# Looked-up ids sent to the partitions by TensorE, and three gathers without an addition behind them

**Trace summary.** One profiled execution on the slowest core, in us unless ns is written; L12 is line 12 of the kernel. 1 busy time (PEld: TensorE's weight loads), 2 busy tenths in 40 slices (PEclk: granted clock), 3 DMA queues, 4 the chain that ended last, 5 costly groups with the idle time before them and its releaser, 6 DMA issues.

```text
span 195.5 us, 3960 instructions; the slowest of 8 cores (192.4 to 195.5 us)
## 1 busy us (share of the span) xinstructions
PE 188.4 (96%) x1474; PEld 119.4 (61%) x1474; DVE 130.3 (67%) x126; ACT 24.3 (12%) x50; POOL 96.2 (49%) x133
## 2 busy tenths in 40 slices
PE   6899699999999999999999999999999999999995
PEld 5686467555665556655556665556665555678682
DVE  0397709679777797777797778798777789760000
ACT  3375501000000000100000000100001000010032
POOL 2888988888888888888988600000000000000000
PEclk9999969999999999999999999999999999999999
DMA  3899804223954665574443313333222000000000
GB/s 67 206 199 239 251 22 127 65 88 83 380 153 112 232 213 145 151 278 127 127 132 123 82 50 109 112 107 111 65 60 93 0 0 3 0 3 0 0 0 0
DMA packets 9222, 21.09 MB, mean 108 GB/s; under 512 B 2299, under 2 KB 2444, under 8 KB 9204
## 3 DMA queue, kind: packets, MB, share of 16 engines
q1 hardware_dynamic: 6706, 18.35, 29.5%
q0 software_dynamic: 2048, 2.10, 6.2%
q10 hardware_dynamic: 450, 0.40, 1.1%
HBM read 20.84 MB, written 0.00 MB: 107 GB/s over the span
## 4 chain that ended last, share of the span: by engine, by line
PE 87%; SPq 6%; DMA 5%; issue 1%; ACT 0%; ACTq 0%
PE T L449 49%; PE z L463 23%; PE T L488 6%; DMA looked_tables<-tbl 5%; SPq L236 4%; PE turn L425 3%; PE T L411 3%; PE T L517 2%; SPq L217 1%; PE z L470 1%; PE T L523 1%; PE z L475 0%; ACT h L348 0%; SPq L229 0%; ACT y_sb L351 0%
## 5 line engine op out<-in xcount | busy, mean ns | idle before, releaser
L391 DVE TENSOR_TENSOR prod<-T,pT 128x1024 f32<-128x1024 f32 x100 | 115.8, 1217 | 36.0 <-PE T L449 30.2
L449 PE MATMUL T<-pT,w 64*128 64x256 f32 x800 | 97.5, 388 | 0.0
L449 PEld LDWEIGHTS T<-pT,w 64*128 64x128 f32 x800 | 74.2, 186 | 27.9 <-issue 21.8
L269 POOL DMA_INDIRECT stage<-tbl,idx x64 | 61.5, 961 | 12.7 <-POOL space L276 9.8
L463 PE MATMUL z<-prod,consts_sb 128*32 128x512 f32 x384 | 46.2, 598 | 0.0
L276 POOL TENSOR_TENSOR space<-space 128x200 f32<-128x200 f32 x64 | 34.2, 534 | 1.3
L463 PEld LDWEIGHTS z<-prod,consts_sb 128*32 128x32 f32 x384 | 10.0, 109 | 22.3 <-issue 22.3
L365 DVE TENSOR_SCALAR onehot<-looked_ids_sb,row_of_sb 125x512 f32<-125x512 int32 x24 | 14.2, 661 | 7.8 <-DMA looked_ids_sb<-looked_ids 7.8
L411 PE MATMUL T<-onehot,looked_tables 125*64 125x256 f32 x128 | 16.2, 413 | 3.2 <-DMA looked_tables<-tbl 3.2
L310 ACT COPY pT<-turn 128x256 f32<-128x256 f32 x16 | 6.0, 373 | 99.6 <-PE turn L425 88.2
L411 PEld LDWEIGHTS T<-onehot,looked_tables 125*64 125x64 f32 x128 | 11.8, 149 | 7.6 <-issue 4.4
(11 more groups left out here) (20 smaller groups left out, 12.3 us busy)
## 6 DMA issues: line engine op xcount, KB each, us to landing
w<-param SPq DMA_DIRECT2D x25, 512.0 KB
looked_tables<-tbl SPq DMA_DIRECT2D x8, 224.0 KB
w_sb<-w SPq DMA_DIRECT2D x7, 256.0 KB
stage<-tbl,idx POOLq DMA_INDIRECT x64
looked_ids_sb<-looked_ids SPq DMA_DIRECT2D x3, 256.0 KB
w_sb<-w SPq DMA_DIRECT2D x1, 512.0 KB
looked_ids_sb<-looked_ids ACTq DMA_DIRECT2D x1, 256.0 KB, 6.1
looked_tables<-tbl SPq DMA_DIRECT2D x8, 26.0 KB
```

Source lines behind the costliest of these rows:

```text
L269: pool.indirect_dma_start(out=stage[:, n, c, x, :], out_offset=None, in_=tables[f][:, :], in_offset=bass.IndirectOffsetOnAxis(ap=idx[:, c, ...
L391: dve.tensor_tensor(prod[:, b % PROD_RING, half, :, :, :], T_slot(h).rearrange("p (t v n) -> p t v n", t=2, v=UNITS_PER_HALF), couples_of( ...
L449: mm = pe.matmul(T_slot(h)[:, UNIT * t + B * v:UNIT * t + B * (v + 1)], w[rows, b % W_RING, cols], pT[rows, couple, :], start=True, stop=True)
```

**Starting point.**

- measured time: 197.81 us, median of 3 (197.49 to 198.42)
- profiled execution: 197.03 us, span of its slowest core 195.5 us
- spans of the cores 0 to 7: 192.4, 195.5, 194.5, 193.2, 194.8, 192.4, 193.9, 194.9 us
- PE busy: 188.4 us, 96%
- DVE, ACT, POOL busy: 130.3, 24.3, 96.2 us
- moved: 21.09 MB, mean 108 GB/s

**Computes.**

```python
e = jnp.stack([tbl_0[ids[:, 0]], ..., tbl_39[ids[:, 39]]], axis=1)   # (2048, 40, 64) float32
p, q = e[:, rowidx], e[:, colidx]                   # the 780 pairs i < j of the 40 fields
z = jnp.einsum('bie,fie,bif->bi', p, param, q)      # param (64, 780, 64): one bilinear form per pair
h = jnp.concatenate([z, dense_ctx], axis=1)         # (2048, 796)
h = jnp.maximum(h @ W_top1 + b_top1, 0.0)           # to 512
h = jnp.maximum(h @ W_top2 + b_top2, 0.0)           # to 256
y = h @ W_top3                                      # to 1
```

**Modification.** The ids of the looked-up fields are loaded as four rows of 512, one each on partitions 0, 32, 64 and 96, in one transfer on ScalarE's queue. VectorE and ScalarE turn two rows each into floats. TensorE multiplies each row with a column of ones (one matmul of 1 x 125 by 1 x 512 per couple), which writes the row to 125 partitions of a PSUM bank, and ScalarE copies that to SBUF as floats; the comparisons read this copy. The four broadcast transfers are gone. TensorE runs 4 matmuls of zeros before the spreading and 2 behind it, where it ran 10. On GpSimd the first three gathers have no addition behind them.

```diff
--- before.py
+++ after.py
@@ -32,11 +32,14 @@
 SHARED = 4
 EAGER_LOADS = 4
 TOWER_AT = 20
-WARM_UP = 10
+
+WARM_UP, STAY_WARM = 4, 2
 
 AHEAD = 5
 
 SPACE = 200
+
+UNSPACED = 3
 
 EARLY_LEAD, LATE_FROM = 1, 11
 LEAD = 2
@@ -134,7 +137,10 @@
         small = sb("small_sb", [P, M1 + 2 * M2])
         b1, b2, w3 = small[:, 0:M1], small[:, M1:M1 + M2], small[:, M1 + M2:M1 + 2 * M2]
         ctx_t = sb("ctx_sb", [CTX, B])
-        looked_ids = sb("looked_ids_sb", [P, len(LOOKED), B], I32)
+
+        looked_ids = sb("looked_ids_sb", [P, 2 * B], I32)
+        ids_as_floats = sb("ids_as_floats", [P, 2 * B])
+        ids_everywhere = sb("ids_everywhere", [P, len(LOOKED_COUPLES), 2 * B])
         looked_tables = sb("looked_tables", [P, len(LOOKED), SLICES, E])
         onehot = sb("onehot", [P, ONEHOTS, 2 * B])
         stage = sb("stage", [P, len(GATHERED_COUPLES), BLOCKS, 2, E])
@@ -145,7 +151,7 @@
         w1 = sb("w1_sb", [P, W1_BLOCKS, H1])
         w2 = sb("w2_sb", [P, M1, H2])
         zeros = sb("zeros", [P, B])
-        ones = sb("ones", [P, 1])
+        ones = sb("ones", [P, P])
         distance = sb("distance", [P, 2, 2 * B])
         started = sb("started", [P, 1])
         space = sb("space", [P, 2, SPACE])
@@ -160,7 +166,8 @@
 
         T = psum("T", [P, T_SLOTS * HALF])
         z = psum("z", [P, UNIT])
-        turn = psum("turn", [P, B])
+        turn_bank = psum("turn", [P, UNIT])
+        turn = turn_bank[:, 0:B]
 
         def T_slot(h):
 
@@ -178,10 +185,16 @@
             bank, slot = divmod(LOOKED_COUPLES.index(F), 2)
             return T_slot(1 + slot)[:, UNIT * bank:UNIT * bank + B]
 
+        spread = [T[:, 0:UNIT], T[:, UNIT:2 * UNIT], z[:, :], turn_bank[:, :]]
+
         ids_loaded = sem("ids_loaded")
         space_cleared = sem("space_cleared")
         spaced = sem("spaced")
-        looked_ids_loaded = [sem(f"looked_ids_loaded{i}") for i in range(len(LOOKED_COUPLES))]
+        looked_ids_loaded = sem("looked_ids_loaded")
+        dve_floats_made = sem("dve_floats_made")
+        act_floats_made = sem("act_floats_made")
+        ids_spread = sem("ids_spread")
+        spread_taken = sem("spread_taken")
         row_of_loaded = sem("row_of_loaded")
         consts_loaded = sem("consts_loaded")
         zeros_ready = sem("zeros_ready")
@@ -212,12 +225,6 @@
 
         block = ctx.enter_context(nc.Block())
 
-        def load_looked_ids(eng, n):
-
-            eng.dma_start(looked_ids[:, 2 * n:2 * n + 2, :].rearrange("p n b -> p (n b)"),
-                          looked_ids_in[n].unsqueeze(0).broadcast_to([P, 2 * B])
-                          ).then_inc(looked_ids_loaded[n], 16)
-
         def reduced_after(h):
 
 
@@ -228,8 +235,6 @@
         def _(sp):
             sp.dma_start(idx[:, :, :], ids_in).then_inc(ids_loaded, 16)
             for n in range(len(LOOKED_COUPLES)):
-                if n:
-                    load_looked_ids(sp, n)
                 for k in (2 * n, 2 * n + 1):
                     table = tables[LOOKED[k]].rearrange("(p t) e -> p (t e)", t=SLICES)
                     for rows in (slice(0, SPREAD_ROWS), slice(SPREAD_ROWS, SLICE_ROWS)):
@@ -271,27 +276,34 @@
                             in_offset=bass.IndirectOffsetOnAxis(ap=idx[:, c, ORDER[f]:ORDER[f] + 1], axis=0),
                         ).then_inc(gathered[n], 16)
                         k = 2 * BLOCKS * n + 2 * c + x
-                        if k:
-                            pool.wait_ge(spaced, k)
+                        if k < UNSPACED:
+                            continue
+                        if k > UNSPACED:
+                            pool.wait_ge(spaced, k - UNSPACED)
                         pool.tensor_tensor(space[:, 1, :], space[:, 0, :], space[:, 0, :], ALU.add
                                            ).then_inc(spaced, 1)
 
         @block.scalar
         def _(act):
+            act.dma_start(looked_ids[0:P:32, :], looked_ids_in).then_inc(looked_ids_loaded, 16)
             act.dma_start(row_of[:, :], row_of_in).then_inc(row_of_loaded, 16)
-            load_looked_ids(act, 0)
+
+            def take_spread(n):
+
+                act.wait_ge(ids_spread, n + 1)
+                act.copy(ids_everywhere[0:SLICE_ROWS, n, :], spread[n][0:SLICE_ROWS, :]).then_inc(spread_taken, 1)
 
             def make_onehots(n):
 
 
-                act.wait_ge(looked_ids_loaded[n], 16)
+                act.wait_ge(spread_taken, n + 1)
                 shared = range(SHARED - 1, SLICES, SHARED)
                 for k, t in enumerate(shared):
                     i = SLICES * n + t
                     if n:
                         act.wait_ge(act_onehot_made, i // SHARED - len(shared) + 1)
                     act.activation(distance[0:SLICE_ROWS, k, :],
-                                   looked_ids[0:SLICE_ROWS, 2 * n:2 * n + 2, :].rearrange("p x n -> p (x n)"),
+                                   ids_everywhere[0:SLICE_ROWS, n, :],
                                    ACT.Abs, bias=row_of[:, t:t + 1], scale=-1.0).then_inc(distance_made, 1)
                 for k, t in enumerate(shared):
                     i = SLICES * n + t
@@ -299,7 +311,7 @@
                     if i >= ONEHOTS:
                         act.wait_ge(onehot_used, (i - ONEHOTS) // SHARED + 1)
                     act.activation(onehot[0:SLICE_ROWS, i % ONEHOTS, :], distance[0:SLICE_ROWS, k, :],
-                                   ACT.Relu, bias=ones[0:SLICE_ROWS, :], scale=-1.0).then_inc(act_onehot_made, 1)
+                                   ACT.Relu, bias=ones[0:SLICE_ROWS, 0:1], scale=-1.0).then_inc(act_onehot_made, 1)
 
             def take_couple(F):
 
@@ -318,14 +330,22 @@
                 act.copy(zs[:, g, 0:cols], z[:, 0:cols]).then_inc(z_taken, 1)
 
             act.wait_ge(ones_ready, 1)
-            act.activation(started[:, :], ones[:, :], ACT.Relu)
+            act.activation(started[:, :], ones[:, 0:1], ACT.Relu)
+            act.wait_ge(looked_ids_loaded, 16)
+            for n in (1, 3):
+                act.copy(ids_as_floats[32 * n:32 * n + 1, :], looked_ids[32 * n:32 * n + 1, :]
+                         ).then_inc(act_floats_made, 1)
+            take_spread(0)
             act.wait_ge(row_of_loaded, 16)
             make_onehots(0)
+            take_spread(1)
 
             act.wait_ge(tables_loaded[0], 64)
             act.dma_start(consts[:, :], consts_in).then_inc(consts_loaded, 16)
             act.dma_start(ctx_t[:, :], ctx_in).then_inc(ctx_loaded, 16)
             for n, F in enumerate(LOOKED_COUPLES):
+                if n + 2 < len(LOOKED_COUPLES):
+                    take_spread(n + 2)
                 if n + 1 < len(LOOKED_COUPLES):
                     make_onehots(n + 1)
                 take_couple(F)
@@ -355,7 +375,7 @@
             def make_onehots(F):
 
                 n = LOOKED_COUPLES.index(F)
-                dve.wait_ge(looked_ids_loaded[n], 16)
+                dve.wait_ge(spread_taken, n + 1)
                 for t in range(SLICES):
                     i = SLICES * n + t
                     if i % SHARED == SHARED - 1:
@@ -380,6 +400,10 @@
 
             dve.memset(ones[:, :], 1.0).then_inc(ones_ready, 1)
             dve.memset(zeros[:, :], 0.0).then_inc(zeros_ready, 1)
+            dve.wait_ge(looked_ids_loaded, 16)
+            for n in (0, 2):
+                dve.tensor_copy(ids_as_floats[32 * n:32 * n + 1, :], looked_ids[32 * n:32 * n + 1, :]
+                                ).then_inc(dve_floats_made, 1)
             dve.wait_ge(row_of_loaded, 16)
             for F in LOOKED_COUPLES:
                 make_onehots(F)
@@ -492,8 +516,19 @@
                         mm.then_inc(h1_summed, 1)
 
             pe.wait_ge(zeros_ready, 1)
-            for _ in range(WARM_UP):
-                pe.matmul(T[:, 0:B], zeros[:, 0:P], zeros[:, :], start=True, stop=True)
+            def warm_up(times):
+
+                for _ in range(times):
+                    pe.matmul(T_slot(1)[:, 0:B], zeros[:, 0:P], zeros[:, :], start=True, stop=True)
+
+            warm_up(WARM_UP)
+            pe.wait_ge(ones_ready, 1)
+            pe.wait_ge(act_floats_made, 2)
+            pe.wait_ge(dve_floats_made, 2)
+            for n in range(len(LOOKED_COUPLES)):
+                pe.matmul(spread[n][0:SLICE_ROWS, :], ones[32 * n:32 * n + 1, 0:SLICE_ROWS],
+                          ids_as_floats[32 * n:32 * n + 1, :], start=True, stop=True).then_inc(ids_spread, 1)
+            warm_up(STAY_WARM)
             for F in TURN_AFTER.get(-1, ()):
                 turn_couple(F)
             for h in range(HALVES):
```

**After the run.** Run time went down by 0.78%.

The changed kernel takes 196.51 us (median of 16 runs) against 197.66 us for the kernel before on the same chips (16 runs). The ratio is 0.9922, with a 95% interval of 0.9895 to 0.9949: 1.5 us faster, between 1.0 and 2.1. The ratio is taken over undisturbed runs alone, 11 of the 16 of the changed kernel with a median of 196.28 us (196.38 us with three of the five others, at 198.6 to 199.0 us, counted in; the last two took over 220 us). The profiled execution took 196.59 us, and its slowest core has a span of 195.0 us.

What follows compares the result with a forecast made beforehand. The opening, fed by transfers, was taken to set the end before an equal tail; bilinear work at about 24.9 us gains 1.7 us against core 4, 3.3 against core 1, some given back: 2.5 us less, 195.3 us, range 193.5 to 197.1.

Steps and rivals of the forecast that it cites:

- The tail is the same on every core, so the opening sets the end: Behind the first bilinear matmul: same tail of 167 to 169 us on each core; end set by when looked-up couples finish.
- some is given back: In the tail: core 0's was 0.6 us longer than core 4's, so part of the opening's gain is lost.
- TensorE never waits long in the tail: Behind the first bilinear matmul: PE never waits long in the 167 to 169 us on each core.
- The missing additions bring gathers forward, and bind nothing at the start: Gathers: three missing additions bring them forward by some 2 us, and bind nothing at the start.
- Spreads take 1.7 falling to 0.85 us each, lookups start at 10.6 us: Opening on PE: warm-ups to about 5 us, four spreads to about 9.8, two warm-ups to 10.6, then the first couple.
- Four couples without a gap are 14.3 us: Lookups on PE: four couples take 14.3 us more, so bilinear work starts at about 24.9 us.
- The rival mechanism that was named: Opening: PE waits between warm-up and spread, stays at 1.2 GHz through spreads and first couples; about 199 us; slower 0.08.
- the 29 us that a loss needed: Start of bilinear work in the strongest way to a slower kernel: near 29 us, for about 199 us; slower 0.08.
- A TensorE without gaps should not show the drop in pace that core 1 had: Lookups: the drop in core 1's last couple, 5.36 us instead of 3.6, should not show on a gapless PE.
- the sum: Whole kernel: opening gains of 1.7 us against core 4 and 3.3 against core 1, some given back: 2.5 us less.

**Why the range held and the gain was smaller than forecast.**

Forecast were 195.3 us, that is 2.5 us less; measured are 196.51 us and 1.5 us less by the ratio. The direction and the range were right; one step was wrong in what it claimed, and others in size.

**The main cause.** The change takes 1 MB of broadcast ids out of a full transfer queue, and so the lookups of TensorE run without waiting for tables: bilinear work starts at 23.93 us on the mean of the cores, 2.14 us sooner. Part of this is given back at about 46 to 50 us. The weights come in loads of two batches, 512 KB each; once TensorE has turned the fifth gathered couple, five such loads are issued within 5 us (on core 0 from 40.5 us). Beside them, the rows of couple 9 (two fields gathered from their tables by GpSimd) and the weights of batch 8 land late, while TensorE, being ahead, needs them sooner. It waits up to 2.7 us, and on the two cores that wait longest for rows it then works for a while at 1.2 GHz. The stretch from the first bilinear matmul to the end grew from 167.88 to 169.35 us. With these weight loads issued early instead, in the changed kernel, it fell to 167.67 us, the same on all cores to 0.1 us, and the kernel took 0.9875 of the time before; the same edit in the old kernel gave 1.0008. With the three additions on GpSimd put back, the ratio is 0.9874 with the loads issued early and 1.0007 with the burst in place.

| ratio to the kernel before | five weight loads in a burst | issued early |
|---|---|---|
| kernel before | 1 | 1.0008 |
| additions taken away alone | 0.9969 | not run |
| spreading alone | 1.0007 | 0.9874 |
| both (the change) | 0.9922 | 0.9875 |

The two kernels at 0.9874 and 0.9875 ran four times each, and their 95% intervals reach 0.6 and 0.8% to either side. So the burst is shown beyond the noise by the two kernels with spreading alone (0.9964 to 1.0049 against 0.9817 to 0.9931), and for the whole change by the stretches; its two ratios overlap.

**"The tail is the same on every core, so the opening sets the end."** Before the change the tails were 167.3 to 168.8 us, in the changed kernel 167.7 to 172.1, longest on the two cores that started first (22.30 and 22.42 us). It was known that core 0, which started first, had a tail 0.6 us longer than core 4, and "some is given back" was said; the size was missed. "TensorE never waits long in the tail" was a misreading: in the kernel before, core 0 waited 1.5 us for a gather at 47 us.

```profile
48.88 0.41 PE L425 MATMUL turn<-consts_sb,stage 128*128 128x128 f32 x2 [1.47 <-DMA stage<-tbl,idx]
```

It stands at the same place in both kernels: the turn of couple 9 came at 48.88 us on core 0 before and at 48.92 after, although bilinear work started 1.2 us sooner there. The last gather of that couple was issued at 42.51 us before and at 42.10 after on this core, whose ids came later than those of others in the changed kernel.

**"The missing additions bring gathers forward, and bind nothing at the start."** This is the step that failed. At the start they bind nothing: with the additions taken away alone, bilinear work started at 25.90 us instead of 26.07. But gathers follow each other at a pace of 1.67 to 1.72 us to 49 us and beyond, so what is saved behind the third is still there at the twenty-fourth, which is the last of couple 9: on core 4 it was issued at 42.79 us before and at 41.45 after. That is 1.3 us, where 2 were named. With the spreading alone, the opening was as short as with the whole change, and the kernel no faster (1.0007). Beside the burst, the removal of the additions is worth the whole measured gain (0.9922 against 1.0007), and without the burst these runs show no worth of it (0.9875 against 0.9874). Without the burst a core that starts at 22.6 to 22.8 us still meets gathers that are too late by their own pace while the additions stand: core 0 waited 0.3 us at 58.7 us in the kernel with spreading alone, and core 4 1.2 us at 59.9 us in the old kernel, both with the loads issued early.

**"Spreads take 1.7 falling to 0.85 us each, lookups start at 10.6 us."** Too dear. The four spreads start within 0.03 us of each other and are through in about 1.2 us on core 0, 2.1 us on core 4, where one alone has two records of 0.7 and 0.6 us on core 0: they run side by side, each on one partition of another quarter of the array. Lookups start at 8.0 to 9.6 us. The Trainium skill, TensorEngine Tiling (Array Packing), section Key Properties, says that different tiles can load weights and multiply in parallel. By that rule four spreads cost what one costs, and the trace agrees.

**"Four couples without a gap are 14.3 us."** On cores 0 and 6 it is 14.2 us. The other six took 14.7 to 16.0 us. The rival mechanism that was named, TensorE staying at the lower of its two levels, came true in part: cores 1, 4 and 7 ran spreads and zeros at half pace (the zeros in 2.07 us where others took 1.13) while the granted clock in the rows reads 1.00, and cores 2, 3 and 5 show a granted clock of about 0.6 from 8 to 12 us. These six cores start bilinear work 1.3 to 3.3 us later than the two fast ones, at 25.6 us at most, and not near the 29 us that a loss needed. Four more matmuls of zeros did not cure it: the kernel with them took 0.9964 of the time before.

**"A TensorE without gaps should not show the drop in pace that core 1 had."** (Its last couple took 5.36 us before the change, where 3.6 is the rule.) TensorE was hardly idle at the opening, and drops came all the same. On cores 2, 3 and 5 the granted clock fell behind a gap of 0.3 to 0.6 us before the lookups, on cores 0 and 6 behind the wait at 46 us, each time for some 3.4 us at 1.2 GHz (on core 2 a mean of 0.62 over 2 us and of 0.53 over the next 2); cores 0 and 6 had a gap of 0.3 us before their lookups too, and no drop there. Whether the small gap is the cause stays open.

The forecast of the end was thus nearer than its steps, and by luck: the opening came out a microsecond better than forecast on the mean (23.93 us against 24.9), and 1.5 us were lost behind it, for which the sum had no term of its own.

**What to carry to other kernels.**

Before an opening is made shorter, look at what waits in the row of the earliest core: the core that is ahead already shows the next limit (here 1.5 us for a gather at 47 us). A series of transfers that follow each other at a fixed pace does not arrive sooner when the rest gets faster; work out which of them is needed first, and count from there. Loads that queue behind one gate leave it as a burst; where the transfer engines have little to do for 10 us beforehand, as here with 16 to 59 GB/s from 16 to 26 us, issue them there, and look at what else must land while a burst runs.

**What was not expected of the hardware.**

Small gathers suffer much from large loads beside them. With the DMA engines at a share of about 1.0 and 320 to 390 GB/s, three gathers of 32 KB on core 0 landed 4.8 to 6.7 us after issue, where two issued just before the burst took 2.3 us. On another core, eight gathers issued at the same times landed after 2.4 to 7.0 us with five weight loads beside them and after 2.4 to 3.8 us with two. Gathers go out on GpSimd's queue and the weights on SyncE's. The Trainium skill, DMA: Bandwidth & Descriptors, section Issuing engines are not separate DMA queues, says that transfers of both run on the same 16 DMA engines and interleave. By that rule another queue gives no shelter, and the trace agrees (7.0 us against 3.8 for the slowest of the eight).

A granted clock of 1.00 in the rows did not mean full pace at the start. This is the stretch from 8 to 10 us on core 4 of the changed kernel:

```profile
8.00:10.00 2.00, 2.00 (x6) 1.11 (x7) 1.55 (x4) 1.91 (x4) 1.82 (x3) 1.00 1.01 269
```

The zeros that run into it (7.64 to 9.71 us) take 2.07 us, and the same four records take 1.13 us on core 0. At the start the durations of like matmuls showed the pace, and the clock column alone did not.
